# A fused early-fusion transformer step on one Trainium2 core: another order of the work in linear attention, and another place for the dense results of the head MLPs

**Profiler page.** One profiled execution on the slowest core, in us unless ns is written; L12 is line 12 of the kernel. 1 busy time (PEld: TensorE's weight loads), 2 busy tenths in 40 slices (PEclk: granted clock), 3 DMA queues, 4 the chain that ended last, 5 costly groups with the idle time before them and its releaser, 6 DMA issues. The chain is left out here.

```text
span 3094.0 us, 49099 instructions
## 1 busy us (share of the span) xinstructions
PE 2564.6 (83%) x12617; PEld 1917.1 (62%) x12618; DVE 1678.7 (54%) x4687; ACT 1161.4 (38%) x2305; POOL 889.5 (29%) x1087
## 2 busy tenths in 40 slices
PE   5997798888858898719999999986786857999985
PEld 2465576666646677606776776752775645777772
DVE  6985333333237777744555555549898553333335
ACT  2364134434324444313333333332674122333331
POOL 0054111112242455562222222220234461222220
PEclk6986657756569888859999999995998558999995
DMA  4982200000099221222111111115002311111104
GB/s 155 283 247 61 69 9 8 8 8 8 4 304 297 56 67 55 58 95 69 48 47 46 47 47 46 47 39 179 7 1 60 108 57 33 37 38 36 36 28 139
DMA packets 203236, 231.04 MB, mean 75 GB/s; under 512 B 19313, under 2 KB 186379, under 8 KB 202363
## 3 DMA queue, kind: packets, MB, share of 16 engines
q1 hardware_dynamic: 181212, 184.35, 20.9%
q0 software_dynamic: 21888, 44.97, 4.2%
HBM read 85.83 MB, written 143.39 MB: 74 GB/s over the span
## 5 line engine op out<-in xcount | busy, mean ns | idle before, releaser
L1480 PE MATMUL x0hps<-big,x0xT 96*128 (+1 forms) x1280 | 475.2, 493 | 0.0
L1451 POOL DMA_INDIRECT expert_out<-x0y,x0at x160 | 155.4, 971 | 492.1 <-ACT x0y L1547 263.2
L1480 PEld LDWEIGHTS x0hps<-big,x0xT 96*128 96x128 f32 (+1 forms) x1280 | 218.8, 191 | 93.6 <-issue 1.8
L1480 PE MATMUL x1hps<-w,x1xT 97*128 (+1 forms) x640 | 235.5, 490 | 0.0
L710 POOL TENSOR_TENSOR la_rs<-la_ss,half 128x12 f32<-128x12 f32 x36 | 81.6, 2268 | 410.6 <-DVE la_ss L874 410.6
L1554 DVE TENSOR_SCALAR region<-x0hps 128x384 f32<-128x384 f32 x160 | 89.2, 558 | 201.6 <-PE x0hps L1480 201.6
L1500 PEld LDWEIGHTS x0yps<-w,big 128*128 128x128 f32 x960 | 164.3, 189 | 44.2 <-issue 1.8
L1500 PE MATMUL x0yps<-w,big 128*128 x960 | 182.4, 325 | 1.3 <-ACT big L1527 1.3
L726 PE MATMUL q_ps<-region,wq 96*128 96x256 f32 (+1 forms) x480 | 169.3, 521 | 13.1 <-DMA wq<-in_attn_wq 9.8
L1451 POOL DMA_INDIRECT expert_out<-x1y,x1at x80 | 77.6, 970 | 344.5 <-ACT x1y L1547 218.9
L1500 PEld LDWEIGHTS x1yps<-w,x1aT 128*128 128x128 f32 x960 | 160.0, 189 | 23.0 <-issue 1.9
(11 more groups left out here) (421 smaller groups left out, 5573.7 us busy)
## 6 DMA issues: line engine op xcount, KB each, us to landing
slot_rows<-empty SPq DMA_DIRECT2D x111, 772.0 KB, 10.3
x0xin<-slot_rows SPq DMA_DIRECT2D x160, 96.5 KB, 1.9
w<-in_w SPq DMA_DIRECT2D x3, 4608.0 KB, 13.4
ga0g<-expert_out SPq DMA_DIRECT2D x36, 384.0 KB, 3.7
big<-in_w SPq DMA_DIRECT2D x16, 576.0 KB, 4.8
x1xin<-slot_rows SPq DMA_DIRECT2D x80, 96.5 KB, 1.9
ga1g<-expert_out SPq DMA_DIRECT2D x36, 192.0 KB, 3.3
h<-h_in SPq DMA_DIRECT2D x1, 3456.0 KB, 10.6
```

What stands on the lines that cost most here:

```text
L1451: pool.indirect_dma_start(out=m.ys, out_offset=bass.IndirectOffsetOnAxis(ap=at[:, s:s + 1], axis=0), in_=y[:, s % 2, :], in_offset=None).t ...
L1480: mm = pe.matmul(hps[:, s, half, 0:HW], xT[0:r, s, k, :], w1[0:r, e, k, half * HW:(half + 1) * HW], start=(k == 0), stop=(k == 1))
```

**Timings so far.**

- time, median of 3 runs: 3098.19 us (3094.86 to 3099.27)
- the profiled execution: 3095.8 us, span 3094.0 us, mean granted TensorE clock 0.816
- busy in the span: PE 2564.6 us (83%), DVE 1678.7 us (54%), ACT 1161.4 us (38%), POOL 889.5 us (29%)
- scaling of linear attention (`la_z`, DVE, 36 times): first start 375.2 us, last start 844.6 us
- scaling of the MLP pipeline (`d0z`, DVE, 72 times): first start 889.8 us, last start 1295.5 us
- expert MLPs of both layers: the costliest PE groups (475.2 + 235.5 us and 182.4 + 169.3 us of matmuls)

**Reference program.**

```python
q = heads(x @ Wq)                      # k, v likewise; k is pooled over 8 tokens by three small MLPs
q = elu(q) + 1
kv = einsum('bhnd,bhne->bhde', kc, vc)
out = einsum('bhnd,bhde->bhne', q, kv) / (q_k_sum + 1e-06)
for i in reversed(range(3)):           # three MLPs on each head's 64 numbers
    out = gelu(layernorm(out @ exp_W[i] + exp_b[i]) * exp_g[i] + exp_be[i])
return out @ Wo + bo
```

**Modification.** In linear attention each step now begins with the projections for the next step, on PE, ACT and DVE alike. The turns and GELUs work on the tile two steps back instead of one, and stand between the two halves of product and state. VectorE scales a tile in the step after its product. For that `la_z` has three buffers instead of two, and `la_sq` one instead of two.

In the MLP pipeline ACT copies both halves of a dense result from PSUM to `z` in SBUF, then squares it there in one instruction of 768 columns instead of two of 384. VectorE scales `z` in place. PE waits for the copy (`yc_ok`) before it overwrites a PSUM buffer, no longer for the scaling.

```diff
--- before.py
+++ after.py
@@ -666,10 +666,10 @@
         q = m.sb(c, "q", [P, 2, HP, 2 * P])
         qi = m.sb(c, "q_img", [P, HP, 4, 2, 32])
         kv_in = m.sb(c, "kv_in", [NPOOL, 2, A0 + VROW])
-        sq = m.sb(c, "la_sq", [P, 2, NH, HD + 1])
+        sq = m.sb(c, "la_sq", [P, NH, HD + 1])
         ss = m.sb(c, "la_ss", [P, 2, NH])
         rs = m.sb(c, "la_rs", [P, 2, NH])
-        z = m.sb(c, "la_z", [P, 2, HP, P])
+        z = m.sb(c, "la_z", [P, 3, HP, P])
         qps = m.psum(c, "q_ps", [P, 2, 512])
         kvps = m.psum(c, "kv_ps", [P, 512])
         y = m.psum(c, "u_ps", [P, 2, 2, 512])
@@ -766,7 +766,7 @@
                     if 2 * i + a >= 1:
                         pe.wait_ge(g_ok, 2 * i + a)
                     for k in range(3):
-                        mm = pe.transpose(tp[:, k * P:(k + 1) * P], z[:, i % 2, 3 * a + k, :], m.ident[:])
+                        mm = pe.transpose(tp[:, k * P:(k + 1) * P], z[:, i % 3, 3 * a + k, :], m.ident[:])
                     mm.then_inc(tp_ok, 1)
 
                 pe.wait_ge(loaded, 16)
@@ -774,21 +774,19 @@
                     project(0, u)
                 for a in range(2):
                     state(0, a)
-                for i in range(NT + 1):
-                    due = list(units.get(i + 1, [])) if i < NT else []
+                for i in range(NT + 2):
+                    for n, u in units.get(i + 1, []) if i < NT else []:
+                        project(n, u)
                     b = text_of(i + 1) if i + 1 < NT else None
                     for a in range(2):
+                        if i >= 2 and a == 0:
+                            turn(i - 2, 0)
                         if i < NT:
                             product(i, a)
-                    for a in range(2):
-                        if i >= 1:
-                            turn(i - 1, a)
+                        if i >= 2 and a == 1:
+                            turn(i - 2, 1)
                         if b is not None:
                             state(b, a)
-                        if due:
-                            project(*due.pop(0))
-                    while due:
-                        project(*due.pop(0))
 
             @block.scalar
             def _(act):
@@ -800,10 +798,10 @@
                     act.activation(ex[:, at % 2, 0:width], qps[:, at % 2, 0:width], ACT.Exp).then_inc(exp_ok, 1)
 
                 def square(i, a):
-                    if a == 0 and i >= 2:
-                        act.wait_ge(ss_ok, i - 1)
+                    if a == 0 and i >= 1:
+                        act.wait_ge(ss_ok, i)
                     act.wait_ge(u_mm, 2 * i + a + 1)
-                    act.activation(sq[:, i % 2, 6 * a:6 * a + 6, :].rearrange("p h e -> p (h e)"), y[:, i % 2, a, 0:HALF],
+                    act.activation(sq[:, 6 * a:6 * a + 6, :].rearrange("p h e -> p (h e)"), y[:, i % 2, a, 0:HALF],
                                    ACT.Square).then_inc(sq_ok, 1)
 
                 def gelu(i, a):
@@ -813,15 +811,16 @@
 
                 for u in range(3):
                     exp(0, u)
-                for i in range(NT + 1):
+                for i in range(NT + 2):
+                    for n, u in units.get(i + 1, []) if i < NT else []:
+                        exp(n, u)
+                    if i >= 2:
+                        gelu(i - 2, 0)
                     for a in range(2):
                         if i < NT:
                             square(i, a)
-                    for a in range(2):
-                        if i >= 1:
-                            gelu(i - 1, a)
-                    for n, u in units.get(i + 1, []) if i < NT else []:
-                        exp(n, u)
+                    if i >= 2:
+                        gelu(i - 2, 1)
                 act.wait_ge(g_ok, 2 * NT)
 
             @block.vector
@@ -871,13 +870,13 @@
 
                 def total(i):
                     dve.wait_ge(sq_ok, 2 * i + 2)
-                    dve.tensor_reduce(ss[:, i % 2, :], sq[:, i % 2], AX, ALU.add).then_inc(ss_ok, 1)
+                    dve.tensor_reduce(ss[:, i % 2, :], sq[:], AX, ALU.add).then_inc(ss_ok, 1)
 
                 def scale(i):
                     dve.wait_ge(rs_ok, i + 1)
-                    if i >= 2:
-                        dve.wait_ge(tp_ok, 2 * (i - 2) + 2)
-                    dve.tensor_tensor(z[:, i % 2].rearrange("p (a b) (e d) -> p a (b e) d", a=2, d=HD),
+                    if i >= 3:
+                        dve.wait_ge(tp_ok, 2 * (i - 3) + 2)
+                    dve.tensor_tensor(z[:, i % 3].rearrange("p (a b) (e d) -> p a (b e) d", a=2, d=HD),
                                       y[:, i % 2, :, 0:HALF].rearrange("p a (h e) -> p a h e", e=HD + 1)[:, :, :, 0:HD],
                                       rs[:, i % 2, :].rearrange("p (a h) -> p a h", a=2).unsqueeze(3).to_broadcast([P, 2, 6, HD]),
                                       ALU.mult).then_inc(z_ok, 1)
@@ -887,16 +886,18 @@
                 for a in range(2):
                     diagonal(0, a)
                 dve.memset(area_b, 0.0).then_inc(zero_b, 1)
-                for i in range(NT):
+                for i in range(NT + 1):
                     b = text_of(i + 1) if i + 1 < NT else None
+                    for n, u in units.get(i + 1, []) if i < NT else []:
+                        elu(n, u)
                     if b is not None:
                         diagonal(b, 0)
-                    total(i)
+                    if i >= 1:
+                        scale(i - 1)
                     if b is not None:
                         diagonal(b, 1)
-                    for n, u in units.get(i + 1, []):
-                        elu(n, u)
-                    scale(i)
+                    if i < NT:
+                        total(i)
 
 
 def landed(i, s, ring=2):
@@ -978,9 +979,9 @@
         banks = 1 if nm else 3
         gps = m.psum(c, tag + "gps", [P, banks, 512])
         cps = gps[:, 0, :] if nm else m.psum(c, tag + "cps", [P, 512])[:]
-        (mm_ok, sq_ok, ss_ok, rs_ok, z_ok, tp_ok, g_ok, w_in, g_in, r_in, hb_ok, p_mm, add_ok, bn_ok, mv_ok, st_ok, norm_ok, t_ok,
+        (mm_ok, yc_ok, sq_ok, ss_ok, rs_ok, z_ok, tp_ok, g_ok, w_in, g_in, r_in, hb_ok, p_mm, add_ok, bn_ok, mv_ok, st_ok, norm_ok, t_ok,
          hx_ok, gt_mm, tT_ok, gd_mm, lg_ok, step, sel_ok, pre_mm, rb_ok, slot_ok, rep_ok, pl_ok, table_ok, sub_ok, exp_ok, rstd_ok, eps_ok) = m.sems(
-            c, tag, "mm_ok sq_ok ss_ok rs_ok z_ok tp_ok g_ok w_in g_in r_in hb_ok p_mm add_ok bn_ok mv_ok st_ok norm_ok t_ok "
+            c, tag, "mm_ok yc_ok sq_ok ss_ok rs_ok z_ok tp_ok g_ok w_in g_in r_in hb_ok p_mm add_ok bn_ok mv_ok st_ok norm_ok t_ok "
             "hx_ok gt_mm tT_ok gd_mm lg_ok step sel_ok pre_mm rb_ok slot_ok rep_ok pl_ok table_ok sub_ok exp_ok rstd_ok eps_ok")
         sent = m.sems(c, tag, " ".join("sent%d" % s for s in range(RS)))
         inside = lambda i: 0 <= i < NT
@@ -1013,7 +1014,7 @@
                         if n:
                             pe.wait_ge(g_ok, 2 * turn_at[n - 1, i] + a + 1)
                         if q >= 2:
-                            pe.wait_ge(z_ok, q - 1)
+                            pe.wait_ge(yc_ok, 2 * q + a - 3)
                         pe.matmul(y[:, q % 2, a, 0:384], m.ones3[:], m.mlp_b3[:, mlps[n], :], start=True, stop=False)
                         for k in range(3):
                             mm = pe.matmul(y[:, q % 2, a, k * P:(k + 1) * P], src(i, 3 * a + k), m.mlp_w[:, mlps[n], :],
@@ -1097,12 +1098,17 @@
             def _(act):
                 def square(n, i):
                     q = dense_at[n, i]
+                    if q >= 4:
+                        act.wait_ge(tp_ok, 2 * turn_at[item[q - 4]] + 2)
+                    for a in range(2):
+                        act.wait_ge(mm_ok, 2 * q + a + 1)
+                        act.activation(z[:, q % 4, 3 * a:3 * a + 3].rearrange("p b n -> p (b n)"), y[:, q % 2, a, 0:384],
+                                       ACT.Copy).then_inc(yc_ok, 1)
                     if q >= 2:
                         act.wait_ge(ss_ok, q - 1)
-                    for a in range(2):
-                        act.wait_ge(mm_ok, 2 * q + a + 1)
-                        act.activation(sq[:, q % 2, 6 * a:6 * a + 6, 0:HD], y[:, q % 2, a, 0:384].rearrange("p (h d) -> p h d", d=HD),
-                                       ACT.Square).then_inc(sq_ok, 1)
+                    act.wait_ge(yc_ok, 2 * q + 2)
+                    act.activation(sq[:, q % 2, :, 0:HD], z[:, q % 4].rearrange("p b (e d) -> p (b e) d", d=HD),
+                                   ACT.Square).then_inc(sq_ok, 1)
 
                 def gelu(n, i):
                     r, at = turn_at[n, i], mlps[n]
@@ -1161,7 +1167,7 @@
 
                 def normalise(n, i):
                     q = dense_at[n, i]
-                    dve.wait_ge(sq_ok, 2 * q + 2)
+                    dve.wait_ge(sq_ok, q + 1)
                     if q == 0:
```

(7 more changed lines are left out.)

**After the run.** The kernel now needs 6.0% less time.

The kernel after takes 2906.88 us (median of 4 runs, 2903.61 to 2916.81) against 3096.53 us before in the same comparison; the ratio is 0.9401 with a 95% interval of 0.9365 to 0.9437.

| | before | after |
|---|---|---|
| span of the profiled execution | 3094.0 us | 2901.8 us |
| start to first scaling of linear attention | 375.2 | 372.8 |
| linear attention, first to last scaling | 469.4 | 258.3 |
| from there to the first scaling of the MLP pipeline | 45.2 | 45.3 |
| MLP pipeline, first to last scaling | 405.7 | 423.5 |

A forecast was written before the change was run, and what follows sets the result against it. Linear attention was taken as bound by TensorE and its clock, the MLP pipeline by VectorE's fixed order with waits for GpSimd. With 143 us off the first and 0 off the second, 3098 - 143 = 2955 us, range 2915 to 3035 us.

The forecast's parts named there:

- q, ready a step ahead, and the moved turns remove nearly all of the 62 us of idle TensorE, down to 10: Linear attention, 420 to 850 us: early q and work between waiting turns cut PE's idle 62 us to 10.
- the clock is at full for three quarters of the time: Linear attention: full clock rises from some 29% to three quarters of the time, so PE's work takes 277 us.
- The forecast took 143 us off linear attention: Linear attention: 277 us of work plus 10 idle against 430 us, so 143 us less.
- a window of 430 us: Linear attention from 420 to 850 us, where PE was busy for 368 us at a mean clock of 0.64.
- The factor of 1.9 between the two levels: TensorE: half-clock work takes 1.9 times as long; eight projection matmuls take 3.78 us against 1.99 at full clock.
- two projections back to back lift the clock: Linear attention: without idle stretches and with two projections as a dense block, the clock should stay up far more.
- the MLP pipeline gains and loses nothing, within 5 us: MLP pipeline: the change removes neither VectorE's work nor its wait for GpSimd, so 0 us, within 5 either way.
- ScalarE's square as 1 us later: MLP pipeline: the square is ready about 1 us later, but mostly early, as VectorE waits for it only 1.9 us.
- The added work of ScalarE itself: MLP pipeline: about 70 us more of copies on ScalarE's 179 us.
- VectorE and GpSimd bound the MLP pipeline: MLP pipeline: VectorE's 284 us of work and 82.3 us of waiting for GpSimd's power make most of 390 us.
- freeing PE's buffer sooner is worth nothing: MLP pipeline: PE is freed sooner from a dense buffer, which does not end the wait; counted within the 0 us.
- The range: Whole kernel: 2915 to 3035 us around a forecast of 2955 us, with chance 0.93 of being faster.

**Why the gain was larger than forecast, and where the steps of the prediction held.**

**The main cause.** Linear attention went from 476 to 263 us because TensorE's granted clock rose from a mean of 0.63 to 0.96 (156 us), and because its idle time fell from 64 to 7 us (57 us). With linear attention changed and the MLP pipeline left as it was, the kernel took 2888.97 us against 3091.76 us. The clock came up and stayed up where two things came together: a block of two projections back to back, in which it rose, and hardly a wait behind it. Runs with one of them at a time show that neither is enough:

| linear attention | stage, us | PE busy | PE idle | clock |
|---|---|---|---|---|
| before | 476 | 412 | 64 | 0.63 |
| projections in a block at the end of the step, q late | 475 | 399 | 76 | 0.64 |
| turns two steps behind and apart, projections as before | 471 | 424 | 47 | 0.60 |
| projections first in a block, turns as before | 438 | 399 | 39 | 0.64 |
| projections early but split, turns two behind | 408 | 382 | 26 | 0.65 |
| projections first in a block, turns apart, one behind | 388 | 344 | 44 | 0.73 |
| the whole change of linear attention alone | 267 | 260 | 7 | 0.94 |

The five kernels between the first and the last ran once each. The early projections bring 38 us alone and the late turns 5 to 10 us, and both together 209 us. The clock shows only its two levels, 0.50 and 1.00, in stretches without a change, and each mean is a share of time between them.

The waits undo the block. In the run with the projections first and the turns as before, a product took 0.94 us after the block and 1.67 us after a wait of 1.38 us for a GELU. With the turns set apart but only one step behind, a wait of 1.81 us for the scaling stood before the fall. The Trainium skill, "TensorE: Matmul & The Clock Gate", section "A second HAM failure mode: psum-queue depth-cycling", tells of a kernel in which short idle times between groups of matmuls made the clock swing between the two levels; the traces agree, with waits of 1.38 and 1.81 us. Shorter ones stood before a fall too: with the projections in a block at the end of the step, the clock fell behind waits of 0.47 and 0.69 us. No run shows how short a wait must be to do no harm.

That the block is needed is shown less cleanly. In the kernel before, TensorE did not idle at all from 420 to 446 us, with single projections only, and stayed at 0.50. But the run with early, split projections also had waits of 1.54 us behind which the clock fell, so no run leaves out the block alone. Nor is the block the only place where the clock rises: in the kernel before, which has no such block of text projections, it rose 15 times and was up for 123 of 476 us in all. One of these rises lies between two groups of eight projections: the one at 518.46 us took 3.78 us, the next took 1.99:

```profile
523.73 1.99 PE L726 MATMUL q_ps<-region,wq 96*128 96x256 f32 x8
```

**That q, ready a step ahead, and the moved turns remove nearly all of the 62 us of idle TensorE, down to 10: right.** 7 us are left in the whole stage.

**That the clock is at full for three quarters of the time: right in kind, too small, and the step that put the forecast outside its range.** A mean of 0.96 is 92% of the time. The forecast took 143 us off linear attention, and 213 were measured. Three things add up.

- The sum was made for a window of 430 us, not for the stage of 476 us. By the same sum the whole stage gives about 162 us (412 us of work at a full-clock share of 26% are 267 us at full clock; 267/(0.75 + 0.25/1.9) = 303, and 11 of idle).
- With 92% in place of 75%, and 7 us of idle, it is about 191 us.
- The share of 26% is one of time, and much of that time TensorE stood idle, waiting for q. Added up over its 15 stretches at full clock, it was busy for 84 of 123 us; so 20% of its work ran at full clock before, not 26%. Then the work is 84 + 328/1.9 = 257 us at full clock, and the sum is about 202 us.

The last 11 us stay open. The factor of 1.9 between the two levels held: the same sequence of matmuls, a step with one projection and no wait, takes 6.47 us from start to start after (386.30 to 392.77) and 12.14 us at half clock in the run with split projections (397.67 to 409.81), a factor of 1.88.

```profile
386.30 1.99 PE L726 MATMUL q_ps<-region,wq 96*128 96x256 f32 x8
...
392.77 3.72 PE L726 MATMUL q_ps<-region,wq 96*128 96x256 f32 x16
```

```profile
397.67 3.78 PE L726 MATMUL q_ps<-region,wq 96*128 96x256 f32 x8
...
409.81 3.78 PE L726 MATMUL q_ps<-region,wq 96*128 96x256 f32 x8
```

**That two projections back to back lift the clock: right, but only with a condition that the prediction did not name.** It put the idle time and the block side by side and priced them as one. It did not see that the second turn's wait for a GELU, and after it the wait for the scaling, would have undone the block: projections first, with the turns as before, left the mean clock at 0.64. It counted the moved turns only among what removes idle time.

**That the MLP pipeline gains and loses nothing, within 5 us: wrong.** It lost 18 us (405.7 to 423.5 us), and with the MLP part alone it took 425.8 us and the kernel was slower by 0.68% (0.34 to 1.02%). The prediction counted ScalarE's square as 1 us later, and argued that VectorE waited for it only 1.9 us in all and so had room. A small wait shows that the square was not late; it does not show by how much it was early. After every fourth tile VectorE holds PE's next dense product back with its choice of places, and then reads the square of that very product at once. In these places there was no slack. Six of the 16 waits after are of this kind (7.4 us together); the others were not followed one by one. This is the timeline after, at such a place: the matmuls of both halves, the copies, the square, and the sum that waited 1.20 us for it.

```profile
917.91 0.94 PE L1020 MATMUL d0y<-mlp_w,big 128*128 128x128 f32 x6
...
918.88 0.49 ACT L1105 ACTIVATE d0z<-d0y 128x384 f32<-128x384 f32 x1 [0.58 <-PE d0y L1020]
...
919.47 0.84 ACT L1110 ACTIVATE d0sq<-d0z 128x768 f32<-128x768 f32 x1
...
920.34 0.97 DVE L1173 TENSOR_REDUCE d0ss<-d0sq 128x12 f32<-128x780 f32 x1 [1.20 <-ACT d0sq L1110]
```

From the start of the last copy to the sum are 1.46 us; the square of half 1 stood there alone before and took 0.49 us, so the way is longer by about 0.97 us. VectorE had 6 such waits before, 7.4 us in all, and has 16 now, 23.6 us in all. With the squares taken from PSUM ahead of the copies, and the copies kept, the wait fell to 7.1 us, the stage to 405.8 us and the ratio to 0.9998 (0.9968 to 1.0028). ScalarE's work hardly changed by that (233 us, 238 with the square last), so the lateness is the cause and not the load. The step that failed is the one that called the square mostly early and the 1 us free: it cost 16 us of waiting. The added work of ScalarE itself, which the prediction put at about 70 us, was 55 us (183 to 238 us in the stage) and cost nothing.

**That VectorE and GpSimd bound the MLP pipeline, and that freeing PE's buffer sooner is worth nothing: right.** The wait for GpSimd's power is 117.7 us after and 118.2 before, and with the buffer freed by the copy but the square on time the stage took 405.8 us, against 405.7. Scaling out of SBUF instead of PSUM was no faster either: 958 ns a tile both times. The Trainium skill, "VectorE: DVE Perf Modes", section "The TRN2 errata — SBUF-src ops pay a fixed extra latency per instruction", has (N + 151)/0.96 ns for an fp32 `tensor_tensor` add; an estimate by it for 768 columns is 957 ns. The trace agrees for this multiplication from both sources.

**The range.** The two errors have opposite signs: linear attention gave about 70 us more than forecast (213 against 143), the MLP pipeline took 18 us. That the total came out only 8 us below the range is owed in part to the second error, and is luck. The lower end of the range, 2915 us, allowed for a gain of 183 us, and that was less than the 191 us that a nearly full clock brings over the whole stage, by the same kind of sum.

**What to carry to other kernels.**

Where the profile shows TensorE busy but at a mean clock between the two levels, look for the two events apart: in which block of matmuls the clock rises, and behind which wait it falls; take the waits behind the block away together, since here waits of 0.47 and 0.69 us stood before a fall as well as waits of 1.38 and 1.81 us. Price the full clock over the whole stage, and count the work that already runs at full clock from the busy time in those stretches, not from the mean clock. And a small wait of an in-order engine is no proof of slack: when a producer gets later by 1 us, look at the tightest step of the cycle, and put what the next engine waits for ahead of what it does not.

**What the runs showed of the hardware that I had not expected.**

A PE without idle time can stay at the half clock. In the kernel before it did so from 420 to 446 us, with only single projections between smaller matmuls:

```profile
420.00:433.00 13.00, 13.00 (x41) 0.50 0.03 9
433.00:446.00 13.00, 13.00 (x42) 0.50 0.01 1
```

And the clock can fall without a wait: after, it was 1.00 from 389 to 545 us, and then fell once, at about 549 us, in a step whose projections are the short ones of an image tile, with no idle time shown on PE. It was back by the start of the next block of sixteen matmuls, which started at 554.70 us and took 3.72 us, as at full clock. With linear attention changed alone, the clock of the same code fell four times (at about 447, 485, 519 and 557 us) with no idle time just before, and its mean is 0.94. What it is in the matmuls themselves that decides this was not tried.

```profile
389.00:545.00 156.00, 154.72 (x1105) 1.00 0.05 15
545.00:558.00 13.00, 13.00 (x65) 0.74 0.03 9
```

The same kind of stretch with linear attention changed alone:

```profile
451.00:484.00 33.00, 33.00 (x211) 1.00 0.05 15
484.00:492.00 8.00, 8.00 (x36) 0.57 0.05 14
```
